# Second difference and weight sums of the last pass of a graph network on GpSimd

### What does this kernel compute?

```python
score = jnp.sum(q_dst * k_src, axis=-1) / np.sqrt(HD)
score = jnp.clip(score, -5.0, 5.0)
attn = jax.nn.softmax(score, axis=0)          # over all edges, per head
msg = attn[..., None] * v_src
h_out = jnp.zeros_like(Q).at[dst].add(msg)
```

### What does the change do?

The addition to zacc and the second difference move from VectorE to GpSimd, which runs them chunk by chunk in a loop of its own. In the last superblock, VectorE still masks the padded edges of the weights, and now waits for GpSimd's addition of two chunks back ahead of it. ScalarE's exponential gets one more wait, for GpSimd's addition of two chunks back, and a nop that carries it, since GpSimd now reads the weights' buffer.

```diff
--- before.py
+++ after.py
@@ -820,12 +820,12 @@
                                     bass.IndirectOffsetOnAxis(ap=staged[:, b, k:k + 1].bitcast(U32), axis=0))\
                                     .then_inc(q.gathered[b], 16)
 
-            def general(name, q, tables, fast_tables=None):
+            def general(name, q, tables, fast=None):
 
                 begin(pool, name)
                 with pool.If(pool.value_load(covered[0:1, 0:1], min_val=0, max_val=1)):
-                    if fast_tables:
-                        gather(q, fast_tables)
+                    if fast:
+                        fast()
                 with pool.Else():
                     gather(q, tables)
 
@@ -860,7 +860,30 @@
             general("passC", pC, [(tab_w, by_src, ga, O0 + H0)])
             general("passD", pD, [(tab_h, by_src, ga, D)])
             general("passE", pE, [(tab_2, by_dst, gb, F2)])
-            general("passF", pF, [(tab_kv, by_src, ga, 2 * D), (tab_q, by_dst, gb, D)])
+
+            def chunks_F(i, last):
+
+                for c, (b, k0, tiles) in enumerate(CHUNKS_F):
+                    c1 = i * NCF + (c + 1)
+                    rest, low = (x[c % 2][:, 0:tiles * D] for x in (cres, clow))
+                    pool.wait_ge(z_ready, c1 + 1)
+                    if last:
+                        pool.wait_ge(z_part, c + 1)
+                    else:
+                        pool.wait_ge(pF.weight, c1)
+                    pool.nop(nofuse=True)
+                    counted = (exv_f if last else ex_f)[c % 2][:, 0:tiles, :]
+                    nc.gpsimd.tensor_tensor(zacc[:, 0:tiles, :], zacc[:, 0:tiles, :], counted, ALU.add).then_inc(z_ready, 1)
+                    pool.wait_ge(pF.rest1, c1)
+                    pool.nop(nofuse=True)
+                    nc.gpsimd.tensor_tensor(low, rest, upper(rest), ALU.subtract).then_inc(pF.part3, 1)
+
+            def run_F():
+                with pool.Fori(0, ITERS - 1) as i:
+                    chunks_F(i, False)
+                chunks_F(ITERS - 1, True)
+
+            general("passF", pF, [(tab_kv, by_src, ga, 2 * D), (tab_q, by_dst, gb, D)], run_F)
             begin(pool, "z_all")
             nc.gpsimd.partition_all_reduce(zall[:, :], zsum[:, :], P, RADD).then_inc(node_step, 1)
 
@@ -1003,6 +1026,8 @@
                         elif not last:
                             queries(i + 1, 0)
                         act.wait_ge(pF.score[3], i * NCF + (c + 1))
+                        act.wait_ge(z_ready, i * NCF + (c + 1))
+                        act.nop(nofuse=True)
                         nc.scalar.activation(ex_f[c % 2][:, 0:n, :], sc_f[c % 2][:, 0:n, :], ACT.Exp).then_inc(pF.weight, 1)
 
                 act.sem_inc(pF.gat, NCF)
@@ -1728,7 +1753,7 @@
                     c1 = i * NCF + (c + 1)
                     ahead = (i, c + 1) if c + 1 < NCF else None if last else (i + 1, 0)
                     _, _, values = chunk_f(c)
-                    message, rest, low = (x[c % 2][:, 0:tiles * D] for x in (cmsg, cres, clow))
+                    message, rest = (x[c % 2][:, 0:tiles * D] for x in (cmsg, cres))
                     weights = ex_f[c % 2][:, 0:tiles, :]
                     dve.wait_ge(pF.weight, c1)
                     dve.wait_ge(pF.scat, c1)
@@ -1752,20 +1777,13 @@
                     if ahead:
                         score_F(*ahead, 1)
                     if last:
-                        counted = exv_f[c % 2][:, 0:tiles, :]
+                        dve.wait_ge(z_ready, c1)
                         nc.vector.scalar_tensor_tensor(
-                            out=counted,
+                            out=exv_f[c % 2][:, 0:tiles, :],
                             in0=dst_key[:, bass.ds(i * BODY + (GO[b] + k0), tiles)].unsqueeze(2).broadcast_to([P, tiles, NH]),
                             scalar=-HALF - 0.5, in1=weights, op0=ALU.is_gt, op1=ALU.mult).then_inc(z_part, 1)
-                        dve.wait_ge(z_part, c + 1)
-                    else:
-                        counted = weights
-                    dve.wait_ge(z_ready, c1)
-                    nc.vector.tensor_tensor(zacc[:, 0:tiles, :], zacc[:, 0:tiles, :], counted, ALU.add).then_inc(z_ready, 1)
                     if ahead:
                         score_F(*ahead, 2)
-                    dve.wait_ge(pF.rest1, c1)
-                    nc.vector.tensor_tensor(low, rest, upper(rest), ALU.subtract).then_inc(pF.part3, 1)
                     if c == 1:
                         row_F(i, 1, 2)
                     elif c == 2:
@@ -1778,7 +1796,7 @@
             with dve.If(dve.value_load(covered[0:1, 0:1], min_val=0, max_val=1)):
                 dve.sem_inc(pF.hotT, 2)
                 dve.sem_inc(pF.taken, 3)
-                dve.sem_inc(z_ready, 1)
+                dve.sem_inc(z_ready, 2)
                 dve.sem_inc(pF.added, 1)
                 for n in range(3):
                     row_F(0, 0, n)
@@ -1789,7 +1807,7 @@
                 superblocks(edges_F)
                 add_F(ITERS - 1)
                 dve.wait_ge(pF.added, ITERS + 1)
-                dve.wait_ge(z_ready, NCF * ITERS + 1)
+                dve.wait_ge(z_ready, NCF * ITERS + 2)
             with dve.Else():
                 with dve.Fori(0, ITERS) as i:
                     general_F(i)
```

### What does the profiler show before the change?

The page is one execution under the profiler, slowest core; times in us unless marked ns, Lnnn a source line. Parts: engine busy times, 40 slices in busy tenths (PEclk is TensorE's granted clock), DMA queues, the critical chain, the costliest instruction groups (busy, mean ns, idle before and its releaser), DMA issues.

```text
span 6020.0 us, 103262 instructions
## 1 busy us (share of the span) xinstructions
PE 3947.9 (66%) x33657; PEld 2974.0 (49%) x33658; DVE 2950.6 (49%) x4942; ACT 910.0 (15%) x2039; POOL 794.7 (13%) x885
## 2 busy tenths in 40 slices
PE   0015555554277677699985999736666588988983
PEld 0013333332155444477764667526665257777761
DVE  6771111111223333366653333435654379889884
ACT  0013333332000000011111111100001221111111
POOL 0017777776000000000000000000000000000000
PEclk6555555555555555688886777756777589999996
DMA  0002222222044200211101000012221011221210
GB/s 23 0 10 38 41 38 38 40 38 34 8 130 142 80 0 0 40 43 45 42 23 44 0 0 0 0 53 92 93 97 47 27 57 56 63 58 57 62 39 11
DMA packets 376880, 257.00 MB, mean 43 GB/s; under 512 B 274834, under 2 KB 308372, under 8 KB 376820
## 3 DMA queue, kind: packets, MB, share of 16 engines
q1 hardware_dynamic: 351028, 228.90, 14.6%
q0 software_dynamic: 25792, 27.29, 1.6%
HBM read 215.21 MB, written 40.88 MB: 43 GB/s over the span
## 4 chain that ended last, share of the span: by engine, by line
PE 36%; issue 28%; DVE 14%; POOL 11%; DMA 6%; SPq 2%; ACT 2%; DVEq 1%; POOLq 0%; PEldq 0%; PEld 0%; ACTq 0%
POOL tab_m L850 11%; PE acc L2158 6%; PE small L2125 5%; PE acc L2077 4%; PE acc L2040 4%; DMA big<-krow_d 4%; PE acc L2111 4%; PE small L2168 3%; PE acc L1833 2%; DVE big L1116 2%; DVE big L1083 2%; DVE big L1208 2%; ACT big L871 1%; DVE big L1585 1%; PE small L2124 1%
## 5 line engine op out<-in xcount | busy, mean ns | idle before, releaser
L850 POOL DMA_INDIRECT tab_m<-big,idx_a x806 | 775.6, 962 | 277.0 <-issue 226.3
L2280 PE MATMUL acc<-big 128*128 x4836 | 619.8, 276 | 0.0
L2280 PEld LDWEIGHTS acc<-big 128*128 128x128 bf16 x4836 | 457.4, 97 | 128.0 <-issue 5.5
L865 POOL PARTITION_ALL_REDUCE zall<-zsum x1 | 0.4, 435 | 3796.4 <-DVE zsum L1801 3796.4
L1987 PE MATMUL acc<-hT,va 128*128 128x128 f32 x434 | 136.3, 461 | 423.1 <-DVE va L1273 422.7
L2158 PE MATMUL acc<-big 128*128 128x128 bf16 x2418 | 357.9, 255 | 32.1 <-issue 30.4
L1077 DVE TENSOR_SCALAR big<-big,iota_p 128x1792 bf16<-128x1792 f16 (+1 forms) x403 | 251.8, 651 | 257.5 <-DMA big<-krow_d 247.1
L2125 PE MATMUL small<-big 128*128 128x128 f32 x1612 | 357.0, 357 | 0.0
L2040 PE MATMUL acc<-big 128*128 x1612 | 260.3, 189 | 100.5 <-DVE ed L1363 41.5
L1987 PEld LDWEIGHTS acc<-hT,va 128*128 128x128 f32 x434 | 100.1, 315 | 450.1 <-DVE va L1273 440.4
L2125 PEld LDWEIGHTS small<-big 128*128 128x128 f32 x1612 | 310.2, 239 | 22.6
(11 more groups left out here) (300 smaller groups left out, 6948.3 us busy)
## 6 DMA issues: line engine op xcount, KB each, us to landing
big<-krow_d SPq DMA_DIRECT2D x93, 448.0 KB, 4.6
big<-krow_s SPq DMA_DIRECT2D x62, 448.0 KB, 3.6
big<-krow_s SPq DMA_DIRECT2D x62, 384.0 KB, 3.5
big<-krow_d SPq DMA_DIRECT2D x62, 384.0 KB, 4.4
big<-tab_m SPq DMA_DIRECT2D x31, 462.0 KB, 3.4
ed<-krow_s SPq DMA_DIRECT2D x31, 448.0 KB, 3.7
tab_m<-big,idx_a POOLq DMA_INDIRECT x806, 2.2
big<-tab_m SPq DMA_DIRECT2D x31, 396.0 KB, 3.2
```

The costliest lines, as they stand in the source:

```text
L850: nc.gpsimd.indirect_dma_start(tab_m[:, :], bass.IndirectOffsetOnAxis(ap=idx_a[:, b, k:k + 1].bitcast(U32), axis=0), mrows[:, b, k, :], No ...
L2280: ins = mm(o, hotT_f[b][w][:, tile], slots_kv[:, 2 * w * 6 * D + part * 2 * D:][:, bass.ds(slots[k] * (6 * D), 2 * D)], start=w == 0 and p ...
```

### How fast was the old version?

| | us |
|---|---|
| time before, median of 3 runs (6015.15 to 6018.64) | 6018.49 |
| profiled execution, its own time | 6021.84 |
| its span | 6020.0 |
| TensorE busy over the span | 3947.9 (66%) |
| VectorE busy | 2950.6 (49%) |
| ScalarE busy | 910.0 (15%) |
| GpSimd busy | 794.7 (13%) |
| steady stretch of pass F, 5000 to 5800 us: TensorE busy | 719.38 of 800.00 |
| same stretch: VectorE busy | 717.45 |
| same stretch: ScalarE busy | 148.19 |
| same stretch: GpSimd busy | 0.00 |
| same stretch: granted TensorE clock | 1.00 |

### Did it help?

New time over old: 1.0029, so close to no change.

| | before | after |
|---|---|---|
| median, us (8 runs each) | 6017.34 (6015.15 to 6024.87) | 6035.86 (6031.31 to 6040.02) |
| ratio after / before | | 1.0029, 95% interval 1.0018 to 1.0040 |
| span of the profiled execution | 6020.0 | 6035.8 |
| pass F, first to last message (L1736 before, L1761 after) | 4869.15 to 5857.22 = 988.07 | 4866.41 to 5868.47 = 1002.06 |
| distance between superblocks, most of them | 32.04 to 32.12 | 32.34 to 32.39 |

The kernel is 18.5 us slower. Pass F is 14.0 us longer, and 3.4 us (4.35 less 0.92) stand behind it.

A forecast was written before the change was run, and what follows sets the result against it. TensorE and VectorE were taken to bound each other in the last pass; -2.4 + 4.7 less about 1.8 absorbed gave +0.5 us times 31, +16 us: 6034 us, range 5960 to 6095.

The forecast's parts named there:

- TensorE and VectorE bound each other, 2.8 and 2.9 us of waiting each: Last pass, steady stretch: TensorE's scatter waits 2.8 us for the second difference, VectorE's product 2.9 us for gather, per superblock.
- the best case that was named: Nothing held up, TensorE loses about 2 us of waiting times 31: 5956 us; faster by over 0.2% had chance 0.37.
- VectorE gains about 2.4 us: Per superblock, from removing the second difference: whole where a one-hot build follows, small where only the exponential follows.
- 0.15 us was expected back: Where only the exponential follows, the next message was to start at about 5210.70 instead of 5210.85.
- The addition to zacc frees nothing: On VectorE, this addition stood in a dependence gap, so moving it was to give no time.
- The second difference ends 1.2 to 1.5 us after the first: GpSimd's subtraction of 512 elements, wake-up included, was to take 1.2 to 1.5 us after the first difference.
- The scatter gains 0.6 to 0.9 us where a one-hot stood between: There VectorE's second difference came 2.1 us behind the first; on GpSimd the scatter was to gain 0.6 to 0.9 us.
- Held up near 4.7 us per superblock, 1.8 us of it absorbed: VectorE's clamps and one-hots wait for GpSimd's subtraction, 0.2 to 0.9 us per chunk; VectorE's 2.9 us of waiting absorbs part.
- +0.5 us was forecast: Net per superblock: -2.4 + 4.7 less about 1.8 absorbed; times 31, +16 us.

### Why was the prediction nearly right, and which of its terms were not?

The prediction was 6034 us; 6035.9 us was measured. Its direction and its mechanism hold: VectorE is held up beside GpSimd, and that costs more than the move gives. But some terms were off, two costs were missing, and the errors made up for each other; that the number came within 2 us is luck.

**The main cause.** VectorE's clamps and one-hot builds are held up while GpSimd makes the second difference, a subtraction of 1.04 or 0.61 us in each chunk. Where it overlapped them, they ended 0.03 to 0.06 us (a clamp) or 0.4 to 0.5 us (a one-hot build) after GpSimd's end, whenever they had started. It was shown by two kernels in which TensorE waited for no second difference: without any the kernel took 5981.2 us, and with GpSimd making it beside the others, for nobody, it took 6050.2 us. These 69 us are the price of GpSimd's company; none of it is the scatter's wait. Some 50 us of them are the longer superblocks (the pass has 31, of eight chunks each; they stand 32.3 to 32.4 us apart instead of 30.7), and the rest of the pass's 67.6 us stands in superblocks in which TensorE's clock fell behind a late one-hot. With only the sums of weights on GpSimd the kernel took 6023.0 us against 6021.0 of before, with only the second difference there 6036.0 us.

The Trainium skill, SBUF — State Buffer, section "Who interferes with whom", says that the two engines share one port pair as an exclusive lock, that VectorE's `tensor_scalar` can take it in a two-port mode, and that `tensor_reduce` never contends. The trace agrees: the one-hot builds and clamps, both `tensor_scalar`, grew from 676 to 1284 ns (1792 columns) and from 172 to 483 ns (16 columns), while the `tensor_reduce` that ran beside GpSimd stayed at 678 to 679 ns.

**The account per superblock**, of 32.07 us before and 32.38 us after:

- Taken off VectorE: five subtractions of 0.60 us and three of 0.34 us between starts, 4.0 us.
- Held up: 75 builds longer by 0.253 us, 49 by 0.608 us and 73 clamps by 0.311 us in 800 us, in all 71.5 us, so 2.9 us in each of 24.7 superblocks.
- Wait for the exponential, which VectorE's own subtraction used to cover: 47.1 us in 800, 1.9 us per superblock.
- Less waiting for the gather: 2.9 to 2.4 us.

The sum is -4.0 + 2.9 + 1.9 - 0.5 = +0.3 us, as measured. The kernel without any second difference bears the account out: nothing is held up there, its wait for the exponential is 1.9 us and its wait for the gather 3.5 us per superblock, so -4.0 + 1.9 + 0.7 = -1.4 us, and its superblocks shrank from 32.07 to 30.7 us.

**Point by point.**

- "TensorE and VectorE bound each other, 2.8 and 2.9 us of waiting each": right. With the second difference gone and nothing in its place the superblock shrank to 30.7 us, 1.4 us less than before, so even a free move would have given some 40 us and not the 61 us of the best case that was named (5956 us).
- "VectorE gains about 2.4 us": this term was set a little high. It is 4.0 less the 1.9 us of exposed exponential, 2.1 us. Where nothing but the exponential follows the second clamp, 0.15 us was expected back, and the message started 0.65 us after that clamp's start instead of 0.69 us, 0.04 us. Counting only the subtraction's duration, 4.7 us, would have been worse.
- "The addition to zacc frees nothing": right. With only the additions on GpSimd the pass took 987.2 us from first to last message, 988.1 before.
- "The second difference ends 1.2 to 1.5 us after the first": at the low end. It takes 1.04 us for 512 elements and 0.61 us for 256, and begins 0.15 us after its release, 1.19 us in all.
- "The scatter gains 0.6 to 0.9 us where a one-hot stood between": right, 0.9 and 0.6 us in the two chunks that were read: it began 2.0 us after the start of the first difference instead of 2.9 us, and 1.9 instead of 2.6. What was missed is that TensorE then stands in front of a one-hot matrix: 30.3 us of new waiting in 800 us, so its waiting grew in sum, 70.7 to 75.3 us. The hold-up is only a part of this new wait. Without any second difference, with one-hot builds as short as before, TensorE waited 35.8 us for them, since it came to them sooner; with the subtraction beside, for nobody, it was 62.1 us.
- "Held up near 4.7 us per superblock, 1.8 us of it absorbed": the mis-sized term. It is 2.9 us: in six of the eight chunks a clamp or a build took 0.25 to 0.74 us more, and in the other two GpSimd was nearly done when the clamp came, and it took its usual 0.18 us. Of this 0.5 us is absorbed. The two errors nearly cancel: +0.5 us was forecast, +0.3 us came, 9 to 10 us for the pass instead of 16.

**What made up the rest.** Two costs were not in the prediction's sum.

First, TensorE's clock. In pass F before, it stayed at the upper level once it had reached it. After, it fell to the lower level for 3.4 us at a time, six times, and the superblocks concerned stand up to 34.0 us apart; against the usual distance they add 5 us. The windows of the changed kernel show the same place in a superblock without and with a fall (busy of PE, PEld, DVE, ACT, POOL with counts, clock, DMA share, GB/s):

```profile
5279.65:5283.65 4.00, 2.28 (x31) 2.05 (x32) 3.93 (x10) 0.76 (x2) 1.72 (x3) 1.00 0.15 41
5283.65:5285.65 2.00, 2.00 (x18) 1.38 (x16) 1.69 (x4) 0.28 (x2) 0.76 (x2) 1.00 0.84 330
...
5312.00:5316.00 4.00, 2.31 (x25) 2.10 (x26) 3.93 (x10) 0.22 (x1) 1.72 (x3) 0.78 0.18 54
5316.00:5318.00 2.00, 2.00 (x13) 1.50 (x11) 1.65 (x4) 0.70 (x2) 0.63 (x2) 0.59 1.00 323
```

TensorE is busy 2.3 of 4 us there in both, first waiting for the second difference and then for the one-hot. So a thin stretch is where it falls, but not each one makes it fall. In the kernel whose second difference GpSimd makes for nobody, where the wait for the one-hot was 1.9 us at that place, the clock fell fifteen times instead of six (0.97 on average over 4900 to 5800 us, 0.99 in the changed kernel, 1.00 before), and its pass took 1012.7 us against 1002.1 in the changed one. It was 29.2 us slower than the kernel before it was measured with, where the changed kernel was 18.5 us slower.

Second, the all-reduce of the sums behind the pass. Waits after, 5870 to 5880 us:

```profile
POOL zall L888 <- issue: 5.8, 1, 5.8
DVE zrec L1821 <- POOL zall L888: 4.0, 1, 4.0
```

The all-reduce starts 5.8 us after GpSimd's last subtraction although nothing that the profile shows holds it, and 3.4 us of that lie behind the last sum, on the path. In each of the four experiments, all with `tensor_tensor` on GpSimd in the pass, the gap was 5.7 to 5.8 us; in the kernel before, with nothing on GpSimd in the pass, it started 0.1 us after the last sum. The Trainium skill, GPSIMD Engine Reference, section "Instruction dispatch", tells of about 6 us for the first call of a newly loaded kernel, with no instruction in the profile; the gap fits this, but no run separated that cause from another.

Together: 9.3 us (0.31 us in some 30 superblocks) + 5.0 us (clock) + 3.4 us (all-reduce) = 17.7 us, against 18.5 us between the medians. The two profiled executions lie 15.8 us apart, as the passes ahead of this one took 2.7 us less in the one after.

### What carries over to other kernels?

Work moved from VectorE to GpSimd is not off VectorE's hands while GpSimd runs: look at which VectorE instruction follows the one that releases GpSimd, and whether it is a `tensor_scalar`, which here ended behind GpSimd's subtraction each time the two overlapped, or a `tensor_reduce`, which kept its 678 to 679 ns. Then ask what the removed instruction covered (here the exponential, 1.9 of 4.0 us), since removing it gives back only what isn't waited for instead. And where TensorE's waits move close together, as here (1.5 us for the second difference and 0.7 us for a one-hot matrix within 4 us), look at its granted clock in windows, not at its average alone.

### What did the runs show of the hardware beside this?

- GpSimd is held up too. Its addition of 16 columns to zacc took 0.22 us in one of three places per superblock, and 0.54 to 0.66 us in the two others, beside VectorE's one-hot builds of two SBUF operands (L1108), where it ended 0.08 us after them. It cost nothing here, as nothing waited for it.
- The lower clock level shows at once in single instructions: 24 gather matmuls took 5.12 us instead of 3.1 us in the kernel whose second difference GpSimd makes for nobody, and from 5256 to 5260 us the granted clock was 0.50 though TensorE was busy throughout, 2.00 of each 2.00 us.
- GpSimd's subtraction costs, by its two sizes, 1.67 ns per element ((1.039 - 0.612) us / 256) and 0.18 us besides, on a float32 and a bf16 input.
